# Gated delta rule of a transformer chain: the order of one unit's work changed, and five engines' programs written out unit by unit

### What does this kernel compute?

```python
B, S, HID = 2, 1024, 256            # of the actual input x
NH, DK, DV = (32, 64, 64)
qkvz = (hidden_states @ w_qkvz.T).reshape(Bsz, Sl, NH, 2 * DK + 2 * DV)
q, k, v, z = jnp.split(qkvz, [DK, 2 * DK, 2 * DK + DV], axis=-1)
...                                 # q, k, v: causal convolution of 4 taps along S, per channel
g = -jnp.exp(A_log) * jax.nn.softplus(a + dt_bias)
beta = jax.nn.sigmoid(b)
q = _l2norm(q) * DK ** (-0.5)
k = _l2norm(k)
def step(Sstate, xs):
    q_t, k_t, v_t, g_t, b_t = xs
    Sstate = Sstate * jnp.exp(g_t)[..., None, None]
    kv = jnp.einsum('bhk,bhkv->bhv', k_t, Sstate)
    delta = (v_t - kv) * b_t[..., None]
    Sstate = Sstate + k_t[..., :, None] * delta[..., None, :]
    o_t = jnp.einsum('bhk,bhkv->bhv', q_t, Sstate)
    return (Sstate, o_t)
_, o = lax.scan(step, S0, (qs, ks_, vs, gs, bs))
var = jnp.mean(o * o, -1, keepdims=True)
o = o * lax.rsqrt(var + EPS) * norm_weight * jax.nn.sigmoid(z)
return o.reshape(Bsz, Sl, VDIM) @ w_out.T
```

### What was edited?

The programs of SyncE, ScalarE, VectorE and GpSimd are written out for the 32 units, as TensorE's was; the loop goes. On TensorE `values_and_keys(1)` stands ahead of `key_products(f, 1)`, `project(p, 0)` stands ahead of the states, the pieces beside the steps move up by one, and two output tiles use other banks. On VectorE the product of the turned keys with `eg` comes first in `keys`, one bank while ScalarE squares the other; `diagonals` and `gather` come ahead of the state updates; and the convolutions and additions lie beside other steps. ScalarE takes half of `outputs` ahead of the key squares and `compacted` ahead of its second copy of `mT`. GpSimd does the last quarter of `y` ahead of `gated`.

```diff
...
         GATE = (B3, B3)
         YB, ZB, ZTB, BELOWB, ABOVEB = B3, A3 + 1, B3 + 1, A3 + 1, D3 + 1
         MEAN = (A3, A3 + 1)
-        POUT = (B3 + 1, A3, A3, B3)
+        POUT = (B3 + 1, B3 + 1, A3, A3)
         UW = (D3, C3)
         KK = (A3, B3)
...
         SUBS = 2 * DB3 - 1
         blocks = lambda v: v.rearrange("p c (h j) -> p j h c", h=2)
 
-        def run(eng, start, step, end):
-
-
-            last = PAIRS3 - 1
-            start((0, 0, 0), (1, 0, 1))
-            step(None, (0, 0, 0), (1, 0, 1), (2, 1, 0))
-            with eng.Fori(0, PAIRS3 - 2) as i:
-                step((2 * i, i, 0), (2 * i + 1, i, 1), (2 * i + 2, i + 1, 0), (2 * i + 3, i + 1, 1))
-                step((2 * i + 1, i, 1), (2 * i + 2, i + 1, 0), (2 * i + 3, i + 1, 1), (2 * i + 4, i + 2, 0))
-            step((UNITS3 - 4, last - 1, 0), (UNITS3 - 3, last - 1, 1), (UNITS3 - 2, last, 0), (UNITS3 - 1, last, 1))
-            step((UNITS3 - 3, last - 1, 1), (UNITS3 - 2, last, 0), (UNITS3 - 1, last, 1), None)
-            step((UNITS3 - 2, last, 0), (UNITS3 - 1, last, 1), None, None)
-            end((UNITS3 - 1, last, 1))
+        def run(start, step, end):
+
+
+            unit = lambda n: (n, n // 2, n % 2) if 0 <= n < UNITS3 else None
+            start(unit(0), unit(1))
+            for n in range(UNITS3):
+                step(*(unit(n + k) for k in (-1, 0, 1, 2)))
+            end(unit(UNITS3 - 1))
 
         @block.sync
...
                     pool.wait_ge(dec_d, 2 * n + 2)
                     pool.tensor_tensor(dec[:, grp(g), :], dec[:, grp(g), :], per_chunk(bep[:, grp(g)]), ALU.mult).then_inc(db_d, 1)
 
-            def solve(f, t=None):
+            def last_quarter(f, t=None):
+
+                n = f[0]
+                pool.wait_ge(sqa, 2 * t[0] + 2) if t else pool.wait_ge(db_d, 2 * n + 2)
+                pool.wait_ge(nt_d, 2 * n + 2)
+                pool.tensor_tensor(y[quarter(3), :, :], nT[quarter(3), :, side(3)], one(3), ALU.mult).then_inc(nc3_d, 1)
+                pool.wait_ge(nc3_d, n + 1)
+
+            def solve(f):
 
                 n = f[0]
                 c = Chain(pool, sub, SUBS * n)
                 eye = ct[:, EYE3]
-                pool.wait_ge(rz, 2 * t[0] + 2) if t else pool.wait_ge(db_d, 2 * n + 2)
-                pool.wait_ge(nt_d, 2 * n + 2)
-                pool.tensor_tensor(y[quarter(3), :, :], nT[quarter(3), :, side(3)], one(3), ALU.mult).then_inc(nc3_d, 1)
-                pool.wait_ge(nc3_d, n + 1)
                 pool.wait_ge(eg_p, 2 * n + 2)
                 c.link(pool.tensor_tensor(xb, eye, eye, ALU.mult))
                 pool.wait_ge(nd_d, n + 1)
...
                     scaled(f)
                 if t:
                     squares(t)
+                if f:
+                    last_quarter(f, t)
+                if t:
                     gated(t)
                 if f:
-                    solve(f, t)
+                    solve(f)
                     sided(f)
                 if p:
                     gates(p)
...
                                              ka[b][rows(h), c, :, :], start=True, stop=True, tile_position=(64 * h, 64 * to))
                     last.then_inc(wk, 1)
 
-                if t:
-                    hold(xa, 4 * n)
                 if f:
                     hold(ev, 6 * f[0] + 6)
                     hold(x_d, 2 * n + 2)
                     turn_keys(f)
                     hold(y4_d, 2 * n + 2)
+                    if t:
+                        hold(xa, 4 * n)
                     decay(f)
                 hold(xtx, 4 * n + 4)
                 hold(xt_d, 2 * n + 2)
...
                     hold(cv_d, 9 * f[0] + 6)
                     hold(dec_d, 2 * f[0] + 2)
                     key_products(f, 0)
-                if f:
-                    hold(k_ev, f[0] + 1)
-                    key_products(f, 1)
                 if t:
                     hold(sqo_d, 2 * n)
                 values_and_keys(1)
+                if f:
+                    hold(k_ev, 3 * f[0] + 3)
+                    key_products(f, 1)
                 key_sums(0)
                 key_sums(1)
                 if f:
                     pe.wait_ge(at_d, 2 * f[0] + 1)
                     decay_upto(f)
+                if p:
+                    pe.wait_ge(at_d, 2 * f[0] + 2)
+                    project(p, 0)
                 hold(mt_d, 2 * n + 2)
                 hold(pt_d, 2 * n + 2)
...
                 def beside(c):
 
                     if c == 0 and p:
-                        pe.wait_ge(at_d, 2 * f[0] + 2)
-                        project(p, 0)
-                    if c == 1 and p:
                         project(p, 1)
-                    if c == 2 and t:
+                    if c == 1 and t:
                         pe.wait_ge(egx, 2 * n + 4 if f else 2 * n + 2)
                         mean_square(t)
-                    if c == 3:
+                    if c == 2:
                         if p:
                             pe.wait_ge(ev, 6 * p[0] + 1)
                         elif f:
                             pe.wait_ge(at_d, 2 * f[0] + 2)
                         project_z(u, 0)
-                    if c in (4, 5) and p:
+                    if c in (3, 4) and p:
                         if t:
-                            pe.wait_ge(lnd, 2 * t[0] + c - 3)
+                            pe.wait_ge(lnd, 2 * t[0] + c - 2)
                         else:
                             pe.wait_ge(egx, 2 * f[0] + 2)
-                        project(p, c - 2)
-                    if c == 6 and t:
+                        project(p, c - 1)
+                    if c == 5 and t:
                         if p:
                             pe.wait_ge(ev, 6 * p[0] + 2)
                         project_out(t, 0)
-                    if c == 7:
+                    if c == 6:
                         pe.wait_ge(zv, 2 * n + 1)
                         project_z(u, 1)
+                    if c == 7 and t:
+                        pe.wait_ge(xa, 4 * n + 1)
+                        project_out(t, 1)
                     if c == 8 and f:
                         hold(ev, 6 * p[0] + 4) if p else hold(lnd, 2 * t[0] + 2)
                         turn_values(f)
                     if c == 9 and f:
                         if p:
-                            pe.wait_ge(xa, 4 * n + 1) if t else pe.wait_ge(ev, 6 * p[0] + 2)
+                            pe.wait_ge(xa, 4 * n + 2) if t else pe.wait_ge(ev, 6 * p[0] + 2)
                         hold(zv, 2 * n + 2)
                         inverse_y(f, (lambda k: project(p, 4, k)) if p else None)
                     if c == 10 and t:
                         pe.wait_ge(v_ev, f[0] + 1) if f else pe.wait_ge(lnd, 2 * t[0] + 2)
-                        project_out(t, 1)
+                        project_out(t, 2)
                     if c == 11 and f:
                         hold(v_ev, f[0] + 1)
-                        hold(ev, 6 * p[0] + 5) if p else hold(xa, 4 * n + 1)
+                        hold(ev, 6 * p[0] + 5) if p else hold(xa, 4 * n + 2)
                         inverse_z(f, (lambda k: project(p, 5, k)) if p else None)
                     if c == 12:
                         if t:
-                            pe.wait_ge(xa, 4 * n + 2)
+                            pe.wait_ge(xa, 4 * n + 3)
                         if f:
-                            inverse_zt(f, (lambda k: out_part(t, 2, k)) if t else None)
+                            inverse_zt(f, (lambda k: out_part(t, 3, 0) if k == 0 else None) if t else None)
                         elif t:
-                            project_out(t, 2)
+                            out_part(t, 3, 0)
                     if c == 13:
                         if f:
                             inverse_below(f)
                         if t:
-                            pe.wait_ge(ev, 6 * p[0] + 6) if p else pe.wait_ge(zv, 2 * n + 2)
-                            project_out(t, 3)
+                            out_part(t, 3, 1)
                     if c == 14 and f:
                         inverse_above(f)
...
 
             def key_squares(f):
                 n = f[0]
-                act.wait_ge(trk, n + 1)
-                act.activation(flat(ksq[:]), ps[:, B3:B3 + 2, :].rearrange("p a n -> p (a n)"), ACT.Square).then_inc(ksq_d, 1)
+                for a in range(2):
+                    act.wait_ge(k_ev, 3 * n + 1) if a else act.wait_ge(trk, n + 1)
+                    act.activation(flat(ksq[:])[:, half(a)], ps[:, B3 + a, :], ACT.Square).then_inc(ksq_d, 1)
 
             def root_logs(f):
...
                     act.activation(parted(wc[:, grp(g), :]), wide(UW[g])[:, :, :, 1, :], ACT.Copy).then_inc(w_d, 1)
                     act.activation(parted(u_[:, grp(g), :]), wide(UW[g])[:, :, :, 0, :], ACT.Copy).then_inc(u_d, 1)
 
+                if t:
+                    outputs(t, 0)
                 if f:
                     key_squares(f)
+                if t:
+                    outputs(t, 1)
```

(102 more changed lines are left out.)

### What does the profiler show before the change?

The page is one execution under the profiler, slowest core; times in us unless marked ns, Lnnn a source line. Parts: engine busy times, 40 slices in busy tenths (PEclk is TensorE's granted clock), DMA queues, the critical chain, the costliest instruction groups (busy, mean ns, idle before and its releaser), DMA issues. The chain is left out here.

```text
span 4820.6 us, 107874 instructions
## 1 busy us (share of the span) xinstructions
PE 4109.9 (85%) x45061; PEld 2478.0 (51%) x45120; DVE 2341.0 (49%) x4073; ACT 1668.1 (35%) x2600; POOL 1264.3 (26%) x1755
## 2 busy tenths in 40 slices
PE   6789759999967859779899589989999889899869
PEld 3333645555534634446556355555555555555546
DVE  5942244545453251440332456666666666666541
ACT  2057122111220113231110345555555555555432
POOL 2000110000015241210000244454455554444412
PEclk9689769999978977889899789998999999889889
DMA  1000000000021510000100000000000000000000
GB/s 46 1 1 1 28 24 1 10 10 7 4 94 56 177 58 0 0 22 1 53 1 1 14 8 9 8 8 8 8 8 8 8 8 8 8 8 8 5 15 18
DMA packets 37930, 91.58 MB, mean 19 GB/s; under 512 B 6993, under 2 KB 27252, under 8 KB 33999
## 3 DMA queue, kind: packets, MB, share of 16 engines
q1 hardware_dynamic: 27150, 69.45, 4.2%
q0 software_dynamic: 6144, 11.62, 0.8%
q10 hardware_dynamic: 4224, 4.19, 0.3%
HBM read 69.96 MB, written 20.45 MB: 19 GB/s over the span
## 5 line engine op out<-in xcount | busy, mean ns | idle before, releaser
L2495 PE MATMUL ps<-h_normT,h_w 128*128 128x512 f32 (+1 forms) x1008 | 476.5, 582 | 76.9 <-DVE h_xx L3074 70.3
L3010 DVE SCALAR_TENSOR_TENSOR h_cv<-h_raw,h_cw,h_cv 128x1023 f32<-128x1023 f32 (+2 forms) x288 | 369.7, 1293 | 20.7 <-ACT h_cv L2842 18.7
L3149 DVE SCALAR_TENSOR_TENSOR h_st<-h_st,d_gcs,ps 128x64 f32<-128x64 f32 x448 | 123.6, 276 | 442.7 <-PE ps L2790 442.2
L2841 ACT ACTIVATE h_raw<-ps 128x512 f32<-128x512 f32 x192 | 114.1, 594 | 469.1 <-PE ps L2495 468.2
L2495 PEld LDWEIGHTS ps<-h_normT,h_w 128*128 128x128 f32 x1008 | 180.9, 211 | 170.8 <-issue 150.1
L2396 POOL TENSOR_TENSOR h_gm<-h_gm,h_tmp 128x15 f32<-128x15 f32 (+7 forms) x480 | 255.3, 532 | 37.6
L837 PE MATMUL ps<-a_probT,a_v 128*128 128x512 f32 x512 | 227.6, 603 | 0.8 <-DVE a_probT L975 0.8
L2395 POOL TENSOR_TENSOR h_tmp<-h_gm 128x15 f32<-128x15 f32 (+7 forms) x480 | 188.9, 394 | 96.5 <-DVE h_gm L3061 61.4
L1960 PE MATMUL ps<-h_normT,e_wgu 128*128 128x512 f32 (+1 forms) x448 | 204.1, 599 | 2.3 <-DMA e_wd<-in_e_wd 1.1
L2790 PEld LDWEIGHTS ps<-h_st,h_mT 64*64 64x64 f32 x1792 | 93.1, 139 | 213.7 <-issue 209.1
L2404 POOL TENSOR_TENSOR h_xT<-h_xx,d_const 32x512 f32<-32x512 f32 x64 | 66.2, 1034 | 487.6 <-DVE h_xx L3097 485.2
(11 more groups left out here) (537 smaller groups left out, 9492.1 us busy)
## 6 DMA issues: line engine op xcount, KB each, us to landing
m_wgu<-in_m_wgu SPq DMA_DIRECT2D x8, 1408.0 KB
h_w<-in_d_w SPq DMA_DIRECT2D x48, 128.0 KB, 2.2
m_wd<-in_m_wd SPq DMA_DIRECT2D x8, 704.0 KB
m_rows_in<-r_zero SPq DMA_DIRECT2D x4, 1024.0 KB, 14.1
e_xe<-m_rows_in SPq DMA_DIRECT2D x8, 512.0 KB
m_rows_out<-e_y ACTq DMA_DIRECT2D x8, 512.0 KB, 11.2
e_wgu<-in_e_wgu SPq DMA_DIRECT2D x1, 3520.0 KB
a_t_raw<-in_t_w SPq DMA_DIRECT2D x4, 768.0 KB
```

The costliest lines, as they stand in the source:

```text
L2495: last = pe.matmul(ps[:, PROJ[m], lo:hi], w[:, kind, k, :], hT[:, k, b * S + tb * BANK + lo:b * S + tb * BANK + hi], start=(k == 0), stop= ...
L3010: dve.scalar_tensor_tensor(out=d, in0=raw[:, kind, 0:S - back], scalar=tap(pr, kind, TAPS3 - 1 - back), in1=d, op0=ALU.mult, op1=ALU.add). ...
L3149: last = dve.scalar_tensor_tensor(out=st[:, q + 1, :], in0=st[:, q, :], scalar=scal(gcs, pr, b)[:, q:q + 1], in1=ps[:, D3 + q % 2, 0:HALF] ...
```

### How fast was the old version?

| | before |
|---|---|
| device time, median of 3 | 4861.91 us (4851.96 to 4862.69) |
| profiled execution: its own time | 4822.35 us |
| profiled execution: span | 4820.6 us |
| TensorE (PE) busy | 4109.9 us, 85% of the span |
| VectorE (DVE) busy | 2341.0 us, 49% |
| ScalarE (ACT) busy | 1668.1 us, 35% |
| GpSimd (POOL) busy | 1264.3 us, 26% |
| granted TensorE clock, mean | 0.886 of full speed |

### Faster or slower?

Faster: a run takes 1.7% less time than it did.

| | before | after |
|---|---|---|
| device time, median | 4862.3 us (4851.96 to 4879.81) | 4783.21 us (4782.48 to 4784.07) |
| ratio, with its 95% interval | | 0.9834 (0.9805 to 0.9862) |
| profiled execution: span | 4820.6 us | 4781.6 us |
| granted TensorE clock, mean | 0.886 | 0.881 |
| first to last unit's first state update | 1794.8 us | 1711.1 us |

The kernel is 79 us faster; 117 us were forecast. So the traces are compared within the delta rule, from the first state update of the first unit to that of the last. It took 83.7 us less, 2.7 us for each of 31 units.

A forecast was written before the change was run, and what follows sets the result against it. It took TensorE to set the delta rule's pace, busy 720.2 of 800 us, its idle time being the possible gain. Terms 77 + 12 + 50 - 22 = 117 us gave about 4745 us; it predicted 4748 us, range 4700 to 4840.

The forecast's parts named there:

- that of the copies: TensorE's wait for the copied values: should go, as key sums then stand behind the key products; 11.7 us.
- the key products' wait: TensorE's second key products, waiting for VectorE's last reading of the turned keys: whole 76.6 us goes, filled by values and keys.
- The wait for the transposed solution: TensorE ahead of the inverse: arrives some 2 us later, solve starts a little sooner; 50 of 70.3 us gained.
- The decays: First key products wait, as ScalarE's squares and outputs stand ahead of the decays: costs 0.7 us a unit, 22 us.
- The rival: Four written-out engines stall on code loading, VectorE's middle steps hold up states: costs 160 us, 4905 us; slower 0.13.

### Why was the prediction right in direction and range, and where its steps failed?

**The main cause.** The kernel became faster, by 79 us, because TensorE no longer waits for VectorE's last reading of the turned keys: 76.6 us over 32 units before, 0.5 us after, and the wait of 11.7 us for ScalarE's copies went with it. With TensorE's order alone changed, which removes both waits, the kernel before took 118 us less. The gain stayed below what this is worth, because the change also moved VectorE's copy of the block below one state step later. TensorE waits 33.8 us for that, and in 27 of 31 units its clock is at half for some time between this wait and the end of the decay. With that one line put back the changed kernel took 4735 us instead of 4783.

That 4783 us lies between the predicted 4700 and 4840 us is in part luck. Of the four terms only that of the copies, 12 us, came out as said; two others were too large, the price of the key products' wait was too low, and the copy of the block below, worth 48 us, had no term. These errors partly cancel.

**The key products' wait: right that it goes, wrong in its price.** The prediction had the values and keys fill the wait, helped by a shorter row of products on VectorE. That order alone, in the kernel before, took 4750 us, and the wait fell from 72.0 to 5.0 us in the states' stretch. But undone in the changed kernel it cost nothing (4778 us, with 3.0 us waited): the rest of the change, in which VectorE's last reading ends 4.8 us behind the turned keys instead of 6.5 us (medians), removes the same wait. The wait for ScalarE's copies did go by the order, as predicted: with the order undone 12.0 us of it came back. The price was mis-sized. The 2.46 us of values and keys that were to fill the wait had been read at a clock of 0.61; at full rate they took 1.96 us. The prediction took the 76.6 us of the key products' wait and nothing for the clock. With the order alone the idle time of the states' stretch fell by 57.4 us, as TensorE now waited 19.1 us for ScalarE's squares of the outputs, and the busy time, for the same work, fell by 68.6 us, since the time at half clock went from 314 to 157 us. Only 48 of these 157 us had lain right behind the wait; 103 lay in the inverse.

**The wait for the transposed solution: the term that failed.** Ahead of the inverse TensorE waits until GpSimd has solved the diagonal blocks and VectorE has transposed the result. This wait was to shrink by 50 us, for TensorE would arrive 2 us later and the solve start sooner. It shrank by 7.6 us, from 70.3 to 62.7. The projection was between the decay and the inverse already and only changed its place; what came in is an output tile, four matmuls that take 1.13 us, not 2. And the solve did not start sooner: its first product begins 2.91 us behind the last matmul of the decay sums, against 2.55 us before (medians of 32 units), as VectorE's `diagonals` now stand behind the second `pT`, which waits for a copy that ScalarE makes behind `compacted`. The solve is no shorter either: 16.5 against 16.2 us, because convolutions of 1.28 us still run beside it. With five of these cut to 64 columns the solve took 12.0 us, the wait fell to 18.2 us and the kernel to 4705 us.

**The decays: the term was too large.** The prediction charged 22 us for the first key products waiting behind ScalarE's reordered work; 5.0 us were waited there, 4.7 of them in a single unit. The same reordering has a use that was not counted: with TensorE's order alone changed, 19.1 us were waited for ScalarE's squares of the outputs, and after the change, which has half of them earlier, no such wait is left.

**What was left out.** The new wait of 33.8 us, and the clock. The diff showed the copy of the block below behind a later state update, and the last joining matmuls read it; no term was set against it. Moved in the same way in the kernel that has only TensorE's order changed, it cost 67 us (4817 against 4750 us) with a wait of 36.6 us: the granted clock of the stretch fell from 0.95 to 0.92, and 80 of the 113 us that were added at half rate lie between the wait and the end of the decay. In the changed kernel the time at half rate there rose from 9 to 150 us, while it fell from 48 to 7 us in the rest of the key side and from 256 to 137 us in the inverse, and the mean clock of the stretch stayed at 0.91.

**The rival was wrong in its sign.** Four engines' programs, written out, were to stall while their code is loaded, and VectorE's fuller middle steps were to hold up the states. Only written out, the kernel was 50 us faster (ratio 0.9908): the wait for the turned keys fell by 18.6 us, and VectorE's product of 16 columns, which no longer starts behind GpSimd's long one, took 12.0 us less; the larger part is clock, with 205 us at half rate instead of 314. Nor were the states held up: TensorE waited 4.2 us for the state updates after the change, 5.6 us before. The gains do not add: the order took 118 us, the writing out 50 us, the whole 79 us, since the first two shorten the same wait and the moved copy gives part of it back. With that copy back the whole (4717 to 4759 us) cannot be told from the order alone (4734 to 4764 us).

**Open.** Why the inverse spent 103 us less at half rate when only the order changed, though its own wait stayed (69.4 us against 70.3), is not shown. Why some units have a gap of up to 2.0 us within the turned keys that ends at nothing the profile shows ("issue", 6.6 us in all after the change), and how far it helps the clock to fall, was not tried. VectorE's `keys` and ScalarE's order were not run alone.

### What carries over to other kernels?

Price a wait of the pacing engine with what its clock does: read the granted clock and the length of equal matmuls, not the idle time alone, and over the whole unit: when the key products' wait went here, two thirds of the half-rate time that went with it lay elsewhere. When work is moved to fill a wait, go through every moved line for the matmul that reads its result; one small copy behind a later step gave back 48 us here. An engine off the path can still hold up another that is on it, so list which of VectorE's operations run beside GpSimd's chain.

### What did the hardware show unexpectedly?

Behind waits of about 1.1 us a unit, among joining matmuls with gaps around them, TensorE's clock fell to 1.2 GHz: up to the end of the decay it stood at 0.50 for some time in 27 of 31 units after the change, 150 us in all, and in 9 units with the copy back, 56 us. In one unit it fell during 2.50 us in which TensorE was busy for 0.54 us. The Trainium skill, "TensorE: Matmul & The Clock Gate", section "What's actually happening", says that the array's clock is set by how busy it has recently been; this stretch agrees.

VectorE and GpSimd stop each other for a whole instruction: a VectorE product of 16 columns took 1.03 us where it started 0.04 us behind a GpSimd product, and ended 0.03 us behind it; it took 0.18 us where it started 0.06 us ahead. A GpSimd product of 48 columns took 1.26 us beside a convolution of 1.28 us; with the convolutions cut, the products of that line took 0.31 us in the mean. The Trainium skill, "SBUF — State Buffer", section "Who interferes with whom", says that a VectorE instruction with two inputs in SBUF, the on-chip memory, contends with a GpSimd instruction that reads SBUF, and that issue order decides who blocks; these rows agree, with 0.10 us of difference in start deciding over 0.85 us.
